# The tanh and product of the last feed-forward unit, placed behind the last attention exponential

## The diff under test

In the order list, `th` of unit 13 moves from between score units 13 and 14 to behind score unit 15, and `si` of unit 13 moves from in front of score unit 15 to the same place. `hh` and `hl` of unit 13 follow as before. No instruction is added or left out.

```diff
             score(12)
             add(("pvn", 2))
             score(13)
-            hidden_unit(("th", 13))
             score(14)
             add(("pvd", 2))
-            hidden_unit(("si", 13))
             score(15)
+            hidden_unit(("th", 13), ("si", 13))
             hidden_unit(("hh", 13), ("hl", 13))
```

## What the kernel has to compute

```python
scores = jnp.einsum('bqhd,bkhd->bhqk', q, k) / jnp.sqrt(jnp.float32(dh))
attn = jax.nn.softmax(scores, axis=-1)
out = jnp.einsum('bhqk,bkhd->bqhd', attn, v).reshape(B, Lq, H)
...
combined = jnp.concatenate([nx, evidence, anchor], axis=-1)
h = jax.nn.silu(jnp.einsum('btc,ecr->bter', combined, e_w1) + e_b1)
expert_out = jnp.einsum('bter,erh->bteh', h, e_w2) + e_b2
g = jax.nn.sigmoid(jax.nn.silu(combined @ gate_w1 + gate_b1) @ gate_w2 + gate_b2)
```

## The kernel as it stood

| | before |
|---|---|
| median of 3 runs | 1439.15 us (1438.07 to 1439.37) |
| the profiled execution | 1438.93 us, span 1437.1 us |
| TensorE (PE) busy | 1373.9 us, 96% |
| VectorE (DVE) busy | 1078.3 us, 75% |
| ScalarE (ACT) busy | 823.2 us, 57% |
| GpSimd (POOL) busy | 489.5 us, 34% |
| granted TensorE clock, mean | 0.991 |
| chain that ended last | PE 73%, DVE 14%, issue 7%, ACT 4%, POOL 1%, DMA 1% |

### One profiled run, no edit

One profiled execution on the slowest core, in us unless ns is written; L12 is line 12 of the kernel. 1 busy time (PEld: TensorE's weight loads), 2 busy tenths in 40 slices (PEclk: granted clock), 3 DMA queues, 4 the chain that ended last, 5 costly groups with the idle time before them and its releaser, 6 DMA issues.

```text
span 1437.1 us, 29049 instructions
## 1 busy us (share of the span) xinstructions
PE 1373.9 (96%) x10618; PEld 965.0 (67%) x10618; DVE 1078.3 (75%) x2292; ACT 823.2 (57%) x1675; POOL 489.5 (34%) x551
## 2 busy tenths in 40 slices
PE   6897999999999999999999999999999999998996
PEld 5455586776768677676867667676766767675665
DVE  5876687877868778787878778787877878785754
ACT  4454837566573756657374655738466574844542
POOL 6212325242432424243242424324242423423232
PEclk9998999999999999999999999999999999999999
DMA  9221020110202011010201101020111102010000
GB/s 296 48 72 45 8 53 19 34 40 14 59 9 54 17 34 41 18 54 9 66 5 34 41 22 49 11 64 5 35 39 27 44 11 64 5 34 19 2 16 15
DMA packets 67038, 55.06 MB, mean 38 GB/s; under 512 B 26832, under 2 KB 63312, under 8 KB 66896
## 3 DMA queue, kind: packets, MB, share of 16 engines
q1 hardware_dynamic: 52032, 35.32, 10.0%
q10 hardware_dynamic: 13072, 13.11, 3.1%
q0 software_dynamic: 1792, 4.78, 1.1%
HBM read 23.84 MB, written 8.62 MB: 23 GB/s over the span
## 4 chain that ended last, share of the span: by engine, by line
PE 73%; DVE 14%; issue 7%; ACT 4%; POOL 1%; DMA 1%; SPq 0%; DVEq 0%; ACTq 0%; POOLq 0%
PE H L1173 31%; PE S L1173 18%; PE O L1173 6%; PE S L1336 4%; DVE h L1138 3%; PE M L1173 3%; PE DN L1173 3%; DVE mx L1022 3%; DVE acc L1154 3%; PE S L1314 2%; DVE vw L1061 2%; PE M L1344 2%; DVE stats L874 1%; PE DN L1344 1%; ACT vw L792 1%
## 5 line engine op out<-in xcount | busy, mean ns | idle before, releaser
L632 POOL TENSOR_TENSOR hs<-h,hs 128x512 f16<-128x512 f32 x224 | 259.2, 1157 | 365.0 <-ACT hs L841 363.6
L1173 PE MATMUL H<-nx,w_n 128*128 128x512 f16 x1344 | 330.0, 382 | 3.6 <-DVE h L1138 3.5
L1173 PEld LDWEIGHTS H<-nx,w_n 128*128 128x128 f16 x1344 | 125.8, 98 | 126.8 <-DVE h L1138 10.1
L1138 DVE SCALAR_TENSOR_TENSOR h<-h,H 128x512 f32<-128x512 f32 x224 | 152.2, 679 | 76.5 <-ACT h L835 76.5
L841 ACT ACTIVATE hs<-h 128x512 f16<-128x512 f32 x224 | 141.2, 630 | 107.5 <-DVE h L1138 106.1
L1022 DVE TENSOR_REDUCE mx<-S 128x4 f32<-128x480 f32 x256 | 155.5, 649 | 52.2 <-PE S L1314 52.1
L1173 PE MATMUL H<-wt,vw 121*128 121x256 f16 x1344 | 184.7, 273 | 0.0
L1173 PEld LDWEIGHTS H<-wt,vw 121*128 121x128 f16 x1344 | 131.3, 98 | 65.1 <-issue 1.1
L1173 PE MATMUL S<-w_ev,ct 128*120 128x512 f16 (+1 forms) x768 | 161.5, 356 | 11.2 <-ACT probs L772 7.8
L772 ACT ACTIVATE probs<-S 120x512 f32<-120x512 f32 x256 | 143.9, 596 | 35.0 <-PE S L1336 33.0
L637 POOL TENSOR_TENSOR x1k<-gp,x1k 128x256 f32<-128x256 f32 x64 | 61.2, 956 | 299.8 <-DVE gp L1159 299.8
(11 more groups left out here) (213 smaller groups left out, 2184.6 us busy)
## 6 DMA issues: line engine op xcount, KB each, us to landing
qst<-feat SPq DMA_DIRECT2D x186, 64.0 KB, 2.0
xin<-in_x ACTq DMA_DIRECT2D x16, 512.0 KB, 4.3
out<-x1k SPq DMA_DIRECT2D x16, 512.0 KB, 2.9
kst<-kvx SPq DMA_DIRECT2D x372, 15.0 KB, 1.8
cin<-in_ctx ACTq DMA_DIRECT2D x16, 240.0 KB, 4.8
hs<-in_L_xcond_e_w POOLq DMA_DIRECT2D x4, 512.0 KB, 10.0
qst<-mth SPq DMA_DIRECT2D x16, 128.0 KB, 3.0
probs<-in_L_xcond_e_w SPq DMA_DIRECT2D x3, 512.0 KB, 10.2
```

Of the source, the lines that this page charges most:

```text
L632: nc.gpsimd.tensor_tensor(hs[:, 1, m, :], h32[:, m % 2, :], hs[:, 0, m, :], ALU.subtract).then_inc(g_hl, 1)
L1138: nc.vector.scalar_tensor_tensor(h32[:, m % 2, :], h32[:, m % 2, :], 1.0, HB[m % 2][:, :], ALU.add, ALU.mult)\
L1173: mm = nc.tensor.matmul(bank, lhsT, rhs, start=first and n == 0, stop=last and n == len(pairs) - 1)
```

## On the chip

Change in run time: +0.52%.

The changed kernel took 1445.92 us (median of 5 runs, 1445.17 to 1447.36) against 1438.24 us (median of 5 runs, 1438.07 to 1439.37) of the kernel before: a ratio of 1.0052, 95% interval 1.0037 to 1.0067. That is 7.7 us more, or 0.51 us in each of the fifteen turns in which an attention and a feed-forward layer are interleaved.

What follows compares the result with a forecast made beforehand. The prediction took TensorE as the bound, only just. Against its 0.5 us gain per turn it set the later copy's delays, expecting a net loss of 15 x 0.63 = 9.4 us, to 1448.5 us, range 1443 to 1451.

Steps and rivals of the forecast that it cites:

- The direction: Whole kernel: slower, because the rounded copy of unit 13 comes about 1.05 us later; chance of slower 0.85.
- The gain at the first vw product: TensorE, first vw product: starts about 0.5 us earlier per turn; left alone 15 x 0.5 = 7.5 us, to 1432 us.
- The third vw product: TensorE waits for the first vw remainder and starts the third vw product some 0.35 us later than before.
- The step that was mis-sized: VectorE up to the fifth vw remainder: only 0.30 us of idle time, so its 1.05 us lag shrinks to about 0.7.
- The forecast's way to a faster kernel: VectorE's remainder chain has more slack than read, TensorE keeps its 0.5 us, about 1432 us; chance of faster 0.08.
- two paths: Third vw product 0.35 us late; VectorE's fifth remainder 0.7 us late, gating later products; loss 0.35 to 0.7 us per turn.

## Afterwards

### Why the prediction came out as it did

**The direction, and the main cause.** The forecast was a loss, because the tanh of the last hidden unit (unit 13), placed behind the last two exponentials, makes ScalarE wait for VectorE's product before it can make the unit's rounded float16 copy, and everything behind that copy comes later. That is what the runs showed. In one turn the rounded copy came 1.05 us later (2.30 us behind the last score product instead of 1.25 us), with a wait of 0.76 us in front of it. Behind it on ScalarE stand the high halves of ao (the attention output) and of vw (context times expert weights); VectorE's remainders wait for these, and TensorE's third vw product waits for the first vw remainder, which frees its PSUM bank.

With the tanh left in its old place and only the copy made 0.94 us later, by a ScalarE copy of 1.05 us put ahead of it, the kernel took 1443.86 us against 1438.42 us: 5.4 us of loss without the move. With the tanh moved as in the change but the first high half of ao put into ScalarE's wait, ahead of the rounded copy, it took 1433.24 us, although the rounded copy was still at 2.30 us. The main cause of the slowdown is thus the queue behind the late copy on ScalarE, not the move's effect on the exponentials, which was a gain.

**The gain at the first vw product.** The forecast said 0.5 us per turn; the product started 0.49 us earlier, and the wait for the exponential, 7.8 us in 15 turns, vanished. It was spent within 5 us: the third vw product waited 0.85 us.

**The third vw product.** Forecast 0.35 us later than before, measured 0.43 us. The first vw remainder moved by 1.05 us as forecast; the forecast compared it with the later of the two starts of the third product that it gave (762.46 rather than the 762.39 of the timeline), which accounts for 0.07 us of the 0.08.

**The step that was mis-sized.** The forecast let VectorE carry its lag of 1.05 us to the fifth vw remainder with only 0.30 us of slack on the way, the one wait for TensorE that it saw in VectorE's rows. So 0.7 us would be left, and it weighted the sum toward that: 0.63 us a turn, 9.4 us. Measured was 0.49 us at the fifth remainder, and by the times 7.7 us, 0.51 us a turn. (The rest of the distance from the forecast 1448.5 us to 1445.92 us is the start: it added to 1439.15 us, the median of three runs of the kernel before, where five give 1438.24 us.)

The slack was larger than that one wait. Between VectorE's normalisation of the first half of the tokens (770.44 before, 774.86 after) and its residual of the second half (771.81, 775.84) the lag fell from 1.04 us to 0.65 us, that is by 0.39 us and not 0.30. Another 0.16 us was lost behind the statistics: in the kernel before, the fifth remainder had been released by ScalarE's high half (its end 773.71, the remainder's start 773.74) and not by VectorE. Part of this is in no wait of the timeline. VectorE's records overlap by about 0.1 us where one follows another without a wait (a remainder that ends at 775.51 + 0.42 = 775.93, and the residual behind it at 775.84), so a chain that closes up gains a little at each former stop. The forecast's way to a faster kernel was that this chain has more slack than it had read. It has, but the 0.5 us were spent at the third product all the same.

**Which path sets the end.** The forecast named two paths, the late third vw product and VectorE's late run, and leaned to the second. In the changed kernel they arrive almost together. TensorE stays 0.43 us late from the third product on: ScalarE's fifth high half, which waited 2.22 us for TensorE in both kernels, started 15.40 us behind the last score product before (773.11) and 15.83 us after (776.92). It ended at 777.52, and VectorE began the fifth remainder at 777.61, 0.49 us late. So the third product's wait would by itself have cost about 15 x 0.43 = 6.5 us; that is an estimate from these rows, and no run had this path alone. With the vw remainder put ahead of the ao remainder on VectorE, the third product started 0.17 us earlier than in the kernel before, and the kernel still took 1442.57 us: VectorE's path alone costs 4.1 us by the medians (2.7 us by the one profiled execution), with a shorter ao remainder than in the changed kernel. The two costs do not add up, since both paths end at the same remainder and only the later one counts.

**How far the tanh may go.** Moved behind the second-last exponential only, the tanh makes the rounded copy 0.40 us late, and the kernel took 1436.06 us, 0.9981 of the time before (0.9972 to 0.9991). The forecast did not look at this: the gain at the first product is whole as soon as the tanh leaves the second-last exponential's way, and the loss comes with the last step.

The move of `si` (VectorE's product with 1 + tanh) in the diff has no effect of its own: no other VectorE step stands in between, so VectorE's order is the same in both kernels; only ScalarE's differs.

The Trainium skill, page "PSUM — Partial Sum Buffer", section "Engine vs sequencer instructions", says that "ScalarE/VectorE/GpSimdE queues are strict FIFO". The trace agrees: in the changed kernel the first high half of ao started at 763.93, 1.88 us after the start of the tanh and behind the copy that had waited 0.76 us. With that high half put ahead of the copy it started 0.48 us after the start of the tanh, so its input had been ready.

### What to carry to other kernels

Before an instruction is pushed back to clear a wait, find the next instruction on the same engine that needs its result by way of another engine (here the rounded copy, by way of VectorE's product). If that round trip was hidden under the work that now goes ahead, it becomes a wait, and the whole queue behind it pays. Such a wait can be filled with ready work from further down the queue, or the move can stop one step earlier; here the first gave 0.9956 of the time before and the second 0.9981, where the full move gave 1.0052. And when a late engine feeds the critical one in several places, clearing the first place shows the next: count the slack of the whole run, not of one wait.

### What the runs showed of the hardware that was not expected

The first ao remainder of a turn on VectorE took 1.18 us before and 1.19 us after, and the second one 0.41 us, with the same shape. The slow one ran beside GpSimd's remainder of unit 13 (764.10 to 765.26 in the turn shown of the changed kernel) and ended 0.29 us behind it. With the first high half of ao put into ScalarE's wait it ran before GpSimd's operation and took 0.42 us; over the whole kernel these 64 operations went from 36.5 us to 25.2 us. This is the group of these instructions in that run (line, engine, operation, tile, shapes, count | busy us, mean ns of one | idle before, releaser):

```profile
L1047 DVE TENSOR_TENSOR ao<-x,ao 128x256 f16<-128x256 f32 x64 | 25.2, 413 | 2.2 <-ACT ao L781 2.2
```

A vw remainder, which reads one of its inputs from PSUM, took 0.69 us both beside GpSimd's operation (756.32 in the run with the wait filled, GpSimd from 755.88 to 757.04) and away from it (769.71 in that run). Another VectorE product, L1038, shows the same as the ao remainder: in the kernel before it took 1.23 us at 756.17, beside GpSimd (755.97 to 757.13), and 0.43 us at 763.01, away from it. The slow ao remainder takes the same time in the kernel before and after, so its length is no part of the 7.7 us. The Trainium skill, page "SBUF — State Buffer", section "Who interferes with whom", says that a VectorE instruction with two SBUF inputs contends with a GpSimd instruction that reads SBUF, and that one with at most one SBUF input, outside the two-port modes, does not. The ao remainder reads x and ao, and GpSimd's remainder h and hs, all in SBUF; the rows agree with both statements.
